# Taking 61 unread TensorE products out of a fused two-layer transformer kernel

## The chip, the cores and the metric

The kernel runs on one core of one Trainium2 chip. The time is the device time of one launch in microseconds (us), from the first to the last instruction with what the launch itself adds; smaller is better. TensorE (PE in the profile) multiplies, VectorE (DVE) and ScalarE (ACT) work on rows and on what PE left in PSUM, GpSimd (POOL) does further elementwise work, SyncE (SP) starts the transfers.

## The reference

Two pre-norm transformer layers over `x` of shape (2, 512, 512), all in float32. In each step the output of a block is added to `x`:

```python
x = x + attn0(layernorm(x), Wq, Wk, Wv, Wo)      # 32 heads of 16, 8 key/value heads, rotary, causal
x = x + ffn0(layernorm(x), w1q, ..., b2)         # silu(gate) * up, tiled weights plus rank-2 terms, 1376 hidden
x = x + attn1(layernorm(x), wq, wk, wv, wo)      # 32 heads of 128, 8 key/value heads, rotary, causal
x = x + ffn1(layernorm(x), w_gate_up, w_down)    # silu(gate) * up, 1376 hidden
```

An attention block is

```python
scores = einsum('bhqd,bhkd->bhqk', q, k_h) / sqrt(HEAD_DIM)
attn = softmax(where(causal, min, scores))
out = einsum('bhqk,bhkd->bhqd', attn, v_h) reshaped @ Wo
```

## The kernel before

**Tiles.** The 1024 tokens are eight tiles of 128. Float32 factors are split into a high and a low part (`_hi`, `_lo`); a product is then three passes on PE (high by high, low by high, high by low), and the splitting is work for ACT (high part), and DVE or POOL (low part).

**Stages.** Each stage is a block in which every engine has its own instruction list, and between blocks all engines meet at a barrier. The stages run in the order `project0`, `attend0`, `feed_forward0`, `attention1` and `feed_forward1`. The order inside a stage is written out by hand as the sequence of calls in the function of each engine, and semaphores tie the lists together. Engines take their lists strictly in that order.

**`project0`** (until about 57.9 us) normalizes the rows and projects them to queries, keys and values. DVE makes normalized rows (`ln.rows`, L140), PE turns them with four transposes of 128x128 (`ln.turn`, L186), ACT copies the high part (`ln.high`, L170), DVE makes the low part (`ln.low`, L153), and then PE multiplies with the weights: `high_passes` (L1058, L1059) and `low_pass` (L1064), into `qbank` (512 columns) and `kvbank` (256 columns). Tiles 0 and 1 are taken together, weight piece by weight piece; from tile 2 on PE takes one tile after the other. DVE rotates queries and keys out of the banks (L975 and those after it).

**`attend0`** runs eight units of four query tiles. In a unit PE turns keys (`turn_keys`, L1382) and queries (`turn_queries`, L1398), makes scores (`scores`, L1418 for one head per bank, L1425 and L1427 for more), DVE takes row maxima (L1754, L244), then PE makes the scores once more in turned form with the maximum taken off (`turned_scores`, L1442 to L1450), ACT takes the exponential (L1976) and the high part, POOL the low part (L2179), and PE weighs the values. The first unit has no earlier unit beside it, so that PE waits for ACT and DVE more often than later.

**`attention1`** opens with projections of unit 0 while DVE still makes the last normalized rows; the rows of tiles 2 and 3 are turned at the end of that opening (L186), and then the scores of unit 0 start (`scores`, by `three`, L365 to L367).

**The unread products.** `keep_busy` (L234) puts `count` products of 128x128 by 128x512 in bf16 on PE. They go to a bank of PSUM whose content nobody reads before it is overwritten, and they raise no semaphore. There are ten calls with 61 products in all: 12 at the start of `project0` (behind a clearing of the tile `idle` by DVE), 8 before the key and value half of tile 2, 9 at its end; 4, 3, 3 and 3 in the first unit of `attend0`, ahead of the scores of each query tile; 5 at the end of `feed_forward0` (`warm`, behind the wait for all of `prodded`), which is the border in front of the second attention; and 7 and 7 around the turning of tiles 2 and 3 in `attention1`.

Of the kernel before, what the change touches and what calls it, by code (L numbers as in the profile page):

```python
# [15 lines left out]
BF16 = mybir.dt.bfloat16  # L16
# [4 lines left out]
P = 128  # L21
B, T, D = 2, 512, 512
# [202 lines left out]
def load_feed_forward_piece(sp, m, inp, s, p):  # L225
# [5 lines left out]
    sp.dma_start(feed_forward_piece(m.raw, s, p), src).then_inc(m.loaded[(3 * s + p) % NRAW], 16)  # L231

def keep_busy(nc, rows, bank, count):  # L234

    for _ in range(count):
        nc.tensor.matmul(bank[:, :].rearrange("p (h n) -> p h n", n=P), rows[:, :],
                         rows[:, :].unsqueeze(1).to_broadcast([P, 512 // P, P]), start=True, stop=True)

# [7 lines left out]
def attention1(nc, m, inp, fresh, ahead):  # L247
# [14 lines left out]
    with ExitStack() as ctx:  # L262
        sb = lambda n, shape, dt=F32: ctx.enter_context(nc.sbuf_tensor(f"a1_{n}", shape, dt))
        ps = lambda n: ctx.enter_context(nc.psum_tensor(f"a1_{n}", [P, 512], F32))
        sem = lambda n: ctx.enter_context(nc.semaphore(f"a1_{n}"))
# [15 lines left out]
        cbank = ps("cbank")  # L281
# [81 lines left out]
        def _(pe):  # L363
# [104 lines left out]
            for u in range(-1, 2 * NG):  # L468
# [44 lines left out]
                if u < 0 and done:  # L513
                    keep_busy(nc, m.ident_b, cbank, 7)
                    ln.turn(pe, 2)
                    ln.turn(pe, 3)
                    keep_busy(nc, m.ident_b, cbank, 7)
                if now:
# [477 lines left out]
def project0(nc, m, inp, fresh):  # L996
# [11 lines left out]
    with ExitStack() as ctx:  # L1008
        sb = lambda n, shape, dt=F32: ctx.enter_context(nc.sbuf_tensor(f"p0_{n}", shape, dt))
# [7 lines left out]
        rot_b = m.rot_b  # L1017
        idle = sb("idle", [P, P], BF16)
        ln_rows = m.head[:, 0:QT, :, :].rearrange("p t h n -> p (t h n)")[:, 0:LayerNorm.RING * D]
# [5 lines left out]
            "w_hi_done", "w_ready", "v_read", "v_ready", "made", "q_rotated", "k_rotated", "summed", "hi_done", "q_ready", "k_ready"))  # L1025
        cast, wo_loaded, wo_hi_done, idle_set = sem("cast"), sem("wo_loaded"), sem("wo_hi_done"), sem("idle_set")
        block = ctx.enter_context(nc.Block())
# [26 lines left out]
        def _(pe):  # L1054
# [11 lines left out]
            halves = ((qbank, slice(0, QW)), (kvbank, slice(QW, W)))  # L1066
            pe.wait_ge(idle_set, 1)
            keep_busy(nc, idle, qbank[2], 12)
            ln.turn(pe, 0)
# [23 lines left out]
            for t in range(2, NT):  # L1093
                ln.wait(pe, t + 1)
                for bank, cols in halves:
                    if t == 2 and bank is kvbank:
                        keep_busy(nc, idle, ln.bank[(t + 2) % len(ln.bank)], 8)
                    if bank is kvbank:
                        pe.wait_ge(v_ready, t - 1)
                    elif t >= 3:  # L1100
                        pe.wait_ge(q_rotated, t - 2)
                    for k in range(KT):
                        high_passes(t, bank, cols, k)
                        last = low_pass(t, bank, cols, k)
                    last.then_inc(made, 1)
                if t + 2 < NT:
                    ln.turn(pe, t + 2)
            keep_busy(nc, idle, ln.bank[0], 9)

# [43 lines left out]
        def _(dve):  # L1153
# [9 lines left out]

            nc.vector.memset(idle[:, :], 0.0).then_inc(idle_set, 1)
            ln.variances(dve, 0)
# [86 lines left out]
def attend0(nc, m, inp):  # L1252
# [31 lines left out]
    with ExitStack() as ctx:  # L1284
# [65 lines left out]
        def _(pe):  # L1350
# [50 lines left out]
            def scores(u, i, x, bank):  # L1401
# [3 lines left out]
                out = claim_score()  # L1405
                if u == 0 and x == 0 and bank == 0:
                    keep_busy(nc, m.ident_b, out, 4 if i == 0 else 3)
                if x == 0 and bank == 0:
# [836 lines left out]
def feed_forward0(nc, m, inp, ahead):  # L2245
# [9 lines left out]
    with ExitStack() as ctx:  # L2255
# [412 lines left out]
        def _(pe):  # L2668
# [105 lines left out]

            def warm():

                pe.wait_ge(prodded, NM * B)
                keep_busy(nc, m.ident_b, ubank, 5)

            down_rank(0)  # L2780
# [136 lines left out]
            down_and_finish()  # L2917
            warm()

# [700 lines left out]
```

## Time and profile before

| | us |
|---|---|
| median of 3 runs | 1345.95 |
| lowest and highest | 1344.69, 1347.98 |
| the profiled execution, its own time | 1345.09 |
| its span, first to last instruction | 1343.3 |
| PE busy in it | 1308.2 |
| DVE, ACT, POOL busy in it | 1037.2, 706.3, 698.3 |

All rows are of the profiled execution. It takes 1345.09 us, 0.86 us below the median, and 1.8 us of it lie outside the span. A line number is that of kernel.py. In a timeline row stand the start, the duration of what is merged in the row, engine, line and operation, output and inputs, and, in brackets, how long the engine was idle just before and what ended that.
### The profile page before, as it was taken

The numbers are of one execution on the slowest core, as the hardware profiler recorded it, in microseconds if no ns is written. First come the engines' busy times: TensorE is split into PE (matmuls) and PEld (weight loads), VectorE is DVE, ScalarE is ACT, GpSimd is POOL, SyncE is SP. The second block draws the span as 40 slices with busy tenths as digits, with TensorE's granted clock in tenths as the row PEclk, the third lists the DMA queues.
The fourth block names the chain that finished last, engine by engine and source line by source line (L and its number), as shares of the span: only waits on it lengthen the run. The fifth ranks groups of instructions, "written<-read, shape, count | busy, mean of one in ns | idle before, by whom it ended". The sixth has DMA issues, their size and how long they took to land. (4 is left out here: it accounts for less than half of the span.)

```text
span 1343.3 us, 20439 instructions
## 1 busy us (share of the span) xinstructions
PE 1308.2 (97%) x6773; PEld 1065.4 (79%) x6773; DVE 1037.2 (77%) x2432; ACT 706.3 (53%) x1550; POOL 698.3 (52%) x643
## 2 busy tenths in 40 slices
PE   8899999999998999999999999999999999899999
PEld 5667777776776888888888888888888887688877
DVE  7989898877588797787778777877877788765553
ACT  3488887775454454545535444544545455444433
POOL 5689997784444542443344335425424433166643
PEclk9999999999999999999999999999999999999999
DMA  4100000101102110111101101101101010112222
GB/s 149 33 10 5 9 5 5 36 17 56 40 8 72 40 39 17 32 32 29 35 17 32 40 9 32 48 9 40 32 17 36 20 29 20 40 47 54 61 70 84
DMA packets 61848, 47.23 MB, mean 35 GB/s; under 512 B 12912, under 2 KB 51184, under 8 KB 61488
## 3 DMA queue, kind: packets, MB, share of 16 engines
q1 hardware_dynamic: 61744, 45.92, 11.6%
q8 instruction: 55, 0.90, 0.3%
q14 instruction: 49, 0.40, 0.1%
HBM read 41.69 MB, written 2.10 MB: 33 GB/s over the span
## 5 line engine op out<-in xcount | busy, mean ns | idle before, releaser
L2179 POOL TENSOR_TENSOR a_p_lo<-a_prob,a_p_hi 128x512 fp32r<-128x512 f32 (+1 forms) x160 | 187.5, 1198 | 23.2 <-ACT a_p_hi L1986 22.2
L738 ACT ACTIVATE a_pt_hi<-a_ring 128x512 fp32r<-128x512 f32 x160 | 94.0, 597 | 163.3 <-PE a_ring L422 163.3
L244 DVE CUSTOM_DVE_ANT_0 a_score<-a_score,mask_w 128x512 f32<-128x512 f32 (+3 forms) x344 | 174.5, 549 | 6.7 <-PE a_score L1418 4.1
L896 POOL TENSOR_TENSOR a_rot_a<-a_rot_a,a_rot_b 128x512 f32<-128x512 f32 x79 | 102.5, 1298 | 145.9 <-DVE a_rot_b L600 145.9
L729 ACT ACTIVATE a_prob<-a_score,a_nmax 128x128 f32<-128x128 f32 (+3 forms) x256 | 132.2, 530 | 57.8 <-DVE a_nmax L244 57.7
L365 PE MATMUL a_xo<-h_hi,w_both 128*128 128x512 f32 x384 | 150.5, 392 | 1.9 <-DVE a_rot_b L600 1.5
L367 PE MATMUL a_xo<-h_hi,w_both 128*128 128x512 f32 x384 | 150.3, 391 | 0.0
L366 PE MATMUL a_xo<-h_lo,w_both 128*128 128x512 f32 x384 | 149.5, 389 | 0.0
L901 POOL TENSOR_TENSOR a_p_lo<-a_rot_a,a_p_hi 128x512 fp32r<-128x512 f32 x79 | 102.4, 1297 | 65.7 <-ACT a_p_hi L755 65.7
L580 DVE TENSOR_TENSOR a_pt_lo<-a_ring,a_pt_hi 128x512 fp32r<-128x512 f32 x160 | 108.6, 687 | 32.1 <-ACT a_pt_hi L738 31.2
L574 DVE TENSOR_SCALAR a_prob<-a_prob,a_rinv 128x128 f32<-128x128 f32 (+3 forms) x256 | 107.9, 464 | 4.8
L906 POOL TENSOR_TENSOR w_both<-raw,w_both 128x512 fp32r<-128x512 f32 x45 | 59.4, 1320 | 86.2 <-ACT w_both L766 86.2
L755 ACT ACTIVATE a_p_hi<-a_rot_a 128x512 fp32r<-128x512 f32 x79 | 49.8, 630 | 103.3 <-POOL a_rot_a L896 103.2
L365 PE MATMUL a_xo<-a_wo_hi,a_c_hi 128*128 128x512 f32 x256 | 102.7, 401 | 1.4 <-DVE a_c_lo L585 1.4
L911 POOL TENSOR_TENSOR a_wo_lo<-raw,a_wo_hi 128x512 fp32r<-128x512 f32 x32 | 42.8, 1349 | 116.5 <-ACT a_wo_hi L780 116.5
L1976 ACT ACTIVATE a_prob<-a_turned 128x512 f32<-128x512 f32 (+1 forms) x160 | 87.4, 550 | 25.8 <-POOL a_p_lo L2179 13.7
L367 PE MATMUL a_xo<-a_wo_hi,a_c_lo 128*128 128x512 f32 x256 | 100.4, 392 | 0.0
L366 PE MATMUL a_xo<-a_wo_lo,a_c_hi 128*128 128x512 f32 x256 | 100.0, 390 | 0.0
L422 PE MATMUL a_ring<-ident,a_prob 128*128 128x128 f32 x640 | 93.6, 272 | 1.7 <-DVE a_pt_lo L580 1.4
L422 PEld LDWEIGHTS a_ring<-ident,a_prob 128*128 128x128 f32 x640 | 77.8, 140 | 19.0 <-DVE a_prob L574 1.9
L1986 ACT ACTIVATE a_p_hi<-a_prob 128x512 fp32r<-128x512 f32 (+1 forms) x160 | 88.8, 584 | 5.6 <-PE a_cbank L1464 4.0
L365 PE MATMUL a_score<-a_p_hi 128*128 128x128 f32 (+3 forms) x256 | 87.5, 342 | 2.9 <-ACT a_prob L729 2.0
(467 smaller groups left out, 3705.2 us busy)
## 6 DMA issues: line engine op xcount, KB each, us to landing
raw<-in_L_attn_wq SPq DMA_DIRECT2D x32, 256.0 KB, 2.8
raw<-in_L_attn_wo SPq DMA_DIRECT2D x32, 256.0 KB, 2.6
raw<-in_L_gate_up_t SPq DMA_DIRECT2D x20, 256.0 KB, 3.1
raw<-in_L_down_t SPq DMA_DIRECT2D x20, 256.0 KB, 2.8
raw<-in_L_attn_wk SPq DMA_DIRECT2D x8, 256.0 KB, 2.9
raw<-in_L_attn_wv SPq DMA_DIRECT2D x8, 256.0 KB, 2.9
out<-x SPq DMA_DIRECT2D x8, 256.0 KB, 2.4
x<-in_L_attn_x SPq DMA_DIRECT2D x3, 512.0 KB, 7.5
```

Source lines behind the costliest of these rows:

```text
L244: return nc.vector.tensor_tensor_reduce(scores, scores, m.mask_w[:, T - n:T], -1.0, LARGE, ALU.add, ALU.min, to)
L365: nc.tensor.matmul(out, l_hi, r_hi, start=start, stop=False)
L366: nc.tensor.matmul(out, l_hi, r_lo, start=False, stop=False)
L367: return nc.tensor.matmul(out, l_lo, r_hi, start=False, stop=stop)
L422: last = nc.tensor.transpose(ring[n % 2][:, h * P:(h + 1) * P], prob[i % 2][:, h, j * P:(j + 1) * P], m.ident[:, :])
L574: last = nc.vector.tensor_scalar(pr, pr, rinv[:, i % 2, h:h + 1], None, ALU.mult)
L580: nc.vector.tensor_tensor(pt_lo[:, n % NPT, :], ring[n % 2][:, :], pt_hi[:, n % NPT, :].bitcast(F32), ALU.subtract).then_inc(ring_read, 1)
L729: nc.scalar.activation(prob[i % 2][:, h, 0:n], score[e % NS][:, (h % per) * n:(h % per + 1) * n], ACT.Exp, bias=nmax[:, i % 2, h:h + 1], s ...
L738: nc.scalar.activation(pt_hi[:, n % NPT, :], ring[n % 2][:, :], ACT.Copy).then_inc(pt_hi_done, 1)
L896: nc.gpsimd.tensor_tensor(of_a, of_a, of_b, ALU.add).then_inc(summed, 1)
L901: nc.gpsimd.tensor_tensor(p_lo[:, u % 2, c, :], products(u, c)[0], p_hi[:, u % 2, c, :].bitcast(F32), ALU.subtract).then_inc(p_ready, 1)
L2179: nc.gpsimd.tensor_tensor(p_lo[:, mm % NP, 0:n], prob[:, mm % NE, 0:n], p_hi[:, mm % NP, 0:n].bitcast(F32), ALU.subtract).then_inc(p_ready, 1)
```

## The change

All ten calls of `keep_busy` go, with the function, the tile `idle`, its clearing on DVE, the semaphore `idle_set` with its wait, and `warm` with its wait for `prodded`. All other instructions stay in their order. The list of PE has 61 products and their weight loads less.

```diff
-def keep_busy(nc, rows, bank, count):
-
-    for _ in range(count):
-        nc.tensor.matmul(bank[:, :].rearrange("p (h n) -> p h n", n=P), rows[:, :],
-                         rows[:, :].unsqueeze(1).to_broadcast([P, 512 // P, P]), start=True, stop=True)
...
@@ attention1, tensor
                 if u < 0 and done:
-                    keep_busy(nc, m.ident_b, cbank, 7)
                     ln.turn(pe, 2)
                     ln.turn(pe, 3)
-                    keep_busy(nc, m.ident_b, cbank, 7)
@@ project0
-        idle = sb("idle", [P, P], BF16)
...
-            pe.wait_ge(idle_set, 1)
-            keep_busy(nc, idle, qbank[2], 12)
             ln.turn(pe, 0)
             ln.turn(pe, 1)
...
                 for bank, cols in halves:
-                    if t == 2 and bank is kvbank:
-                        keep_busy(nc, idle, ln.bank[(t + 2) % len(ln.bank)], 8)
                     if bank is kvbank:
                         pe.wait_ge(v_ready, t - 1)
...
                 if t + 2 < NT:
                     ln.turn(pe, t + 2)
-            keep_busy(nc, idle, ln.bank[0], 9)
...
-            nc.vector.memset(idle[:, :], 0.0).then_inc(idle_set, 1)
@@ attend0, scores
                 out = claim_score()
-                if u == 0 and x == 0 and bank == 0:
-                    keep_busy(nc, m.ident_b, out, 4 if i == 0 else 3)
                 if x == 0 and bank == 0:
                     pe.wait_ge(q_read, QT * u + i + 1)
@@ feed_forward0, tensor
-            def warm():
-
-                pe.wait_ge(prodded, NM * B)
-                keep_busy(nc, m.ident_b, ubank, 5)
-
...
             down_and_finish()
-            warm()
```

PE's list from the end of `project0` into the first unit of `attend0`, before (`p0_` and `a0_` are names of the two stages; `hbank`, `qkbank` take turned keys and queries, `score0`, `shared`, `score2` the scores):

```order
L237 MATMUL p0_turned0<-p0_idle 128x512 x9
L1008 UNCONDITIONAL_BRANCH
L1349 UNCONDITIONAL_BRANCH
L1382 MATMUL a0_hbank<-ident,f_hi 128x128 x2
L1382 MATMUL a0_hbank<-ident,f_lo 128x128 x2
L1398 MATMUL a0_qkbank<-ident,h_hi 128x128 x4
L237 MATMUL a0_score0<-ident_b 128x512 x4
L1425 MATMUL a0_score0<-a0_k_rows,a0_q_rows 128x256 x2
```

The same place in the list after:

```order
L1054 MATMUL p0_kvbank1<-p0_w_lo,h0_hi 128x256
L999 UNCONDITIONAL_BRANCH
L1333 UNCONDITIONAL_BRANCH
L1366 MATMUL a0_hbank<-ident,f_hi 128x128 x2
L1366 MATMUL a0_hbank<-ident,f_lo 128x128 x2
L1382 MATMUL a0_qkbank<-ident,h_hi 128x128 x4
L1407 MATMUL a0_score0<-a0_k_rows,a0_q_rows 128x256 x2
```

The last projection now stands directly ahead of the barrier and the turned queries directly ahead of the first scores; nothing else moved but the line numbers.

PE's list at the end of the opening of `attention1`, before (`xo1` is the last projection of the opening, `score2` and `score0` first take turned rows, then scores):

```order
L367 MATMUL a1_xo1<-h_hi,w_both 128x512
L237 MATMUL a1_cbank<-ident_b 128x512 x7
L186 MATMUL a1_score2<-ident,a1_prob1 128x128 x4
L186 MATMUL a1_score0<-ident,a1_prob1 128x128 x4
L237 MATMUL a1_cbank<-ident_b 128x512 x7
L365 MATMUL a1_score0<-a1_p_hi 128x128
```

And after:

```order
L360 MATMUL a1_xo1<-h_hi,w_both 128x512
L186 MATMUL a1_score2<-ident,a1_prob1 128x128 x4
L186 MATMUL a1_score0<-ident,a1_prob1 128x128 x4
L358 MATMUL a1_score0<-a1_p_hi 128x128
```

Between the last projection and the first scores only the eight transposes are left.

## Rows read from the trace of the kernel before

**Rows 1.** The profile page, part 1: busy time, share of the span, instructions.
```profile
PE 1308.2 (97%) x6773; PEld 1065.4 (79%) x6773; DVE 1037.2 (77%) x2432; ACT 706.3 (53%) x1550; POOL 698.3 (52%) x643
```

**Rows 2.** Instructions of L237: duration ns min/median/max, first and last start us.
```profile
L237 PE MATMUL p_turned<-p_idle x17: 379/379/390, 22.6 to 55.7; 128*128 128x512 bf16 x17
...
L237 PE MATMUL p_qbank<-p_idle x12: 609/634/634, 1.0 to 5.7; 128*128 128x512 bf16 x12
```

**Rows 3.** Stretches: length, busy PE PEld DVE ACT POOL, PEclk, DMA share, GB/s.
```profile
24.00:27.00 3.00, 1.05 (x8) 0.58 (x6) 3.00 (x10) 0.00 (x0) 1.22 (x1) 1.00 0.01 3
27.00:30.00 3.00, 3.00 (x16) 2.90 (x15) 3.00 (x9) 2.05 (x4) 1.94 (x4) 0.52 0.00 0
...
54.00:57.00 3.00, 2.04 (x10) 0.71 (x9) 2.94 (x10) 1.53 (x3) 0.87 (x2) 1.00 0.00 0
...
314.00:317.00 3.00, 1.26 (x5) 0.74 (x6) 2.80 (x8) 1.85 (x5) 0.24 (x1) 1.00 0.49 184
317.00:320.00 3.00, 3.00 (x9) 2.17 (x10) 1.98 (x4) 0.95 (x2) 0.48 (x1) 0.54 0.00 0
```

**Rows 4.** Timeline of PE, `project0`, from its first turned rows.
```profile
7.20 1.06 PE L186 MATMUL p_turned<-ident,head 128*128 128x128 f32 x8 [0.90 <-DVE head L140]
9.34 0.47 PE L1058 MATMUL p_qbank<-p_w_hi,h_hi 128*128 128x512 f32 x1 [1.07 <-ACT p_w_hi L1122]
...
16.77 0.66 PE L186 MATMUL p_turned<-ident,head 128*128 128x128 f32 x4 [0.48 <-DVE head L140]
...
26.42 0.38 PE L1058 MATMUL p_kvbank<-p_w_hi,h_hi 128*128 128x256 f32 x1 [1.95 <-DVE vw L1203]
```

**Rows 5.** Timeline of PE at the lower clock.
```profile
28.37 0.41 PE L1064 MATMUL p_kvbank<-p_w_lo,h_hi 128*128 128x256 f32 x1
28.58 1.06 PE L186 MATMUL p_turned<-ident,head 128*128 128x128 f32 x4
```

**Rows 6.** Timeline of DVE, `project0`.
```profile
9.71 0.69 DVE L153 TENSOR_TENSOR h_lo<-p_turned,h_hi 128x512 fp32r<-128x512 f32 x1 [0.53 <-ACT h_hi L170]
...
18.91 0.69 DVE L153 TENSOR_TENSOR h_lo<-p_turned,h_hi 128x512 fp32r<-128x512 f32 x1
...
24.36 0.68 DVE L975 TENSOR_TENSOR p_rot_a<-p_qbank,mask_w 128x512 f32<-128x512 f32 x1
```

**Rows 7.** Timeline of PE, first unit of `attend0`.
```profile
57.89 0.41 PE L1382 MATMUL a_hbank<-ident,f_hi 128*128 128x128 f32 x2 [1.85 <-PEq L1008]
...
60.07 0.47 PE L1425 MATMUL a_score<-a_k_rows,a_q_rows 128*128 128x256 f32 x2 [0.25 <-DVE a_k_rows L1766]
...
61.07 0.60 PE L1398 MATMUL a_qkbank<-ident,h_hi 128*128 128x128 f32 x4
...
69.70 0.36 PE L1448 MATMUL a_turned<-a_q_max,a_k_both 128*128 128x256 f32 x1 [1.22 <-DMA a_k_both<-a_k_rows]
```

**Rows 8.** Timeline of DVE, first unit of `attend0`.
```profile
63.02 0.69 DVE L1754 TENSOR_REDUCE a_nmax<-a_score 128x2 f32<-128x512 f32 x1 [0.92 <-PE a_score L1427]
...
70.73 0.57 DVE L244 CUSTOM_DVE_ANT_0 a_score<-a_score,mask_w 128x384 f32<-128x384 f32 x1 [0.64 <-PE a_score L1418]
```

**Rows 9.** Timeline of PE around the unread products of `attention1`.
```profile
421.44 0.60 PE L186 MATMUL a_score<-ident,a_prob 128*128 128x128 f32 x4
...
425.79 0.30 PE L365 MATMUL a_score<-a_p_hi 128*128 128x128 f32 x1 [0.95 <-DVE h_lo L153]
...
428.50 0.28 PE L367 MATMUL a_score<-a_p_hi,a_p_lo 128*128 128x256 f32 x1
430.05 0.44 PE L365 MATMUL a_score<-a_p_hi 128*128 128x384 f32 x1 [1.26 <-ACT a_prob L729]
```

**Rows 10.** Timeline of DVE behind the first scores of `attention1`.
```profile
427.35 0.30 DVE L244 CUSTOM_DVE_ANT_0 a_score<-a_score,mask_w 128x128 f32<-128x128 f32 x1 [1.70 <-PE a_score L367]
```

**Rows 11.** Timeline of DVE and PE at the border before `attention1`.
```profile
399.81 0.68 DVE L2545 TENSOR_TENSOR x<-f_out,x 128x512 f32<-128x512 f32 x1
...
400.81 0.47 PE L365 MATMUL a_xo<-h_hi,w_both 128*128 128x512 f32 x1 [0.32 <-PEq L2255]
```

More of the change, by code:

```diff
@@ L1025, in project0 @@
             "w_hi_done", "w_ready", "v_read", "v_ready", "made", "q_rotated", "k_rotated", "summed", "hi_done", "q_ready", "k_ready"))
-        cast, wo_loaded, wo_hi_done, idle_set = sem("cast"), sem("wo_loaded"), sem("wo_hi_done"), sem("idle_set")
+        cast, wo_loaded, wo_hi_done = sem("cast"), sem("wo_loaded"), sem("wo_hi_done")
         block = ctx.enter_context(nc.Block())
```

## The prediction

> **What bounds the kernel now.** I read the page's busy times first: PE is busy for 97% of the span, DVE for 77% [rows 1]. Over the whole kernel PE is the bound, and 61 products less look like a gain. Next I read where the 61 products stand, then the idle time behind each group, then the granted clock around them, because a product that nobody reads can act on the time in two ways only: by what it takes from PE, and by what it does to PE's clock. At their places PE is not the bound. Behind the 12 products of the start PE waits for DVE's rows, 0.90 us [rows 4]; behind the 8 it waits 1.95 us for DVE [rows 4]; behind the 9 it waits 1.85 us at the barrier [rows 7]; behind the first four of the first attention it waits 0.25 us, behind the second seven of the second attention 0.95 us [rows 7, 9].
>
> **Price of a product, and of the lower clock.** The products of the start last 634 ns against 379 ns later [rows 2], and their starts lie (5.7 - 1.0) / 11 = 0.43 us apart. So PE is at 1.2 GHz there, though the record shows 1.00 before its first change. The eight transposes behind them cost 0.11 us each (1.06 us for 8, less the tail), which is the higher level; four transposes at the lower one take the same 1.06 us, 0.21 us each [rows 4, 5]. A product of 256 columns starts 0.21 us before the next instruction at the lower clock [rows 5], while the 24 score products from 425.79 to 428.50 take 2.71 / 23 = 0.12 us each at the higher one [rows 9]. So what PE does costs 1.8 to 2 times as much at the lower clock. When it falls: after 1.05 us of busy PE in the slice 24 to 27 it is 0.52 in the next, after 1.26 us in 314 to 317 it is 0.54; after 2.04 us in 54 to 57, nearly all of it unread products, it stays [rows 3].
>
> **The change part by part.**
>
> *Direct saving: 0.* 12 x 0.43 and 49 products of at most 0.38 us come out of waits that last longer than they do. Only the first seven in `attention1` stand directly in front of needed work, the transposes at 421.44, which show no idle time before them [rows 9]; but the first scores at 425.79 waited for DVE's low part [rows 9], which comes after later links of that chain. Bounds 0 and -1.5 us (seven starts at some 0.21 us); I take 0.
>
> *Start, 12 products: +1.0 us.* PE now idles to 7.20 and meets its first real work at 1.2 GHz. The first four transposes take 0.4 us more, and DVE's and PE's next steps shift by that. Then comes a block that is dense from 9.34 to 16.77 but for 0.48 us before the next transposes [rows 4]. With the 12 products the clock rose between 5.7 and 7.2, that is 4.7 to 6.2 us after the first of them [rows 2, 4]; after the fall at 27 it was low for nearly the slice of 3 us, with PE full [rows 3]. I take 4.4 us of low clock from 9.7 on (bounds 2.8 and 6.2), half of which is lost: 2.2 us (1.4 to 3.1). The transposes of 16.77 then come 0.4 + 2.2 - 0.2 (small waits inside) - 0.48 = 1.9 us later. They reach DVE through ACT; DVE's low part at 18.91 had no idle time before it [rows 6], and by the durations of the turn (0.66) and of ACT's copy (about 0.6, as DVE's own 0.69) the copy was ready near 18.1, so 0.85 us are absorbed: +1.05, taken as 1.0. The lower bound is what DVE is pushed by the late first transposes, 0.4, since it waited for them at 9.71 [rows 6]. The upper one, with 3.1 us lost, is 2.0. From 24.36 on DVE is full, 3.00 of 3.00 us in both slices [rows 3], so what it is late stays to the barrier at 57.9.
>
> *Tile 2, 8 products: 0.* PE idles from about 22.8 to 26.42. But the clock fell there before as well, with the 8 products in place [rows 3], and DVE was full all the while. 0 to +0.3 us.
>
> *End of the projection (9) and first unit (13): +2.0 us.* Without the 9, PE is idle from about 54.0 to 57.89 [rows 3, 7], 3.9 us, longer than the stretches before either fall. The clock is then low at 57.89 or falls shortly behind it, and the 13 products that made the first unit dense are gone too. On the chain to DVE's maximum at 63.02, which waited 0.92 us for PE [rows 8], stand: four turned keys (+0.4), two score banks from 60.07 to 61.07 (+0.85, with 1.00 us at the higher clock), four turned queries (+0.4), and a bank of 768 columns, three eighths of those two (+0.35). That is +2.0 us at 63.02. Until 69.70 further banks and turns would add about 1.2 us more, but at 69.70 PE waited 1.22 us for a transfer and DVE 0.64 us at 70.73 [rows 7, 8]. That transfer is itself late by no more than the turned keys, 0.4. So +2.0 us leave the first unit if the clock is back by about 65 to 68. Bounds +1.0 (back early, both waits absorb) and +3.5.
>
> *Border, 5 products: 0.* DVE's last addition runs to 399.81 + 0.68 = 400.49, and both engines start behind the barrier at 400.81 [rows 11]. DVE's addition alone keeps it there. PE is idle 1.4 us at most, between dense stretches. 0 to +0.2 us.
>
> *Second attention, 14 products: +1.7 us.* Between the last projection, before 420, and the scores at 425.79 PE has only eight transposes left, less than 1 us in nearly 6. The clock falls, and the scores run at 1.2 GHz. The block of 24 goes from 0.12 to 0.21 us each: the first 12 finish 1.1 us later, which DVE feels at once, as it waited for them 1.70 us [rows 10], and the last 12 finish 2.2 us later, of which 1.26 us lay idle behind them [rows 9]. DVE's work on the second half is late by about 1.9 us, PE's next product by 1.2 (the exponentials it waits for are that late). Between the two I take 1.7, bounds +0.6 (clock back within the block) and +2.3.
>
> The first 12 of the block have 128 columns, and no row here has such a product at 1.2 GHz; the nearest, transposes of 128 columns, doubled. The Trainium skill, TensorE: Matmul & The Clock Gate, section Back-to-back issue gap, gives the columns over 1.2 GHz for the gap, 107 ns for 128 of them, which is no more than they take now; by it this term would be 0.6 us instead of 1.7.
>
> **Sum.** 1.0 + 0 + 2.0 + 0 + 1.7 = +4.7 us. Against the profiled execution that is 1345.09 + 4.7 = 1349.8; it lies 0.86 below the median of the runs, which gives 1345.95 + 4.7 = 1350.6 us, +0.35%. The bounds of all terms together are +2.0 (without the -1.5 above) and 2.0 + 0.3 + 3.5 + 0.2 + 2.3 = +8.3.
>
> **The rivals.**
>
> *The slack takes most of it.* Each shift meets waits: 0.48 and 0.85 us in the projection, 1.22 and 0.64 in the first unit, 1.26 in the second attention. For it speaks that the terms end at 0.4, 1.0 and 0.6 then; against it that DVE, which is full from 24 on, has none itself. 1347.9 us.
>
> *The clock stays low through the first unit.* What is left there is sparse and to a large part transposes: 8 of the first instructions, 4 before each tile. If these don't bring the clock back, PE goes on at 1.2 GHz until the unit becomes dense at about 75. PE then loses another 4 to 7 us of its work from 68 to 75 less some waits, about +3.5 more: 1354 us. For it speaks that the slices that kept the clock did so on unread products [rows 3]; against it that at half the rate the same work fills twice the time. The Trainium skill, TensorE: Matmul & The Clock Gate, section Part 4: PE-mode transpose, says that transposes don't count as a busy PE in the same way; it would lead to this rival. No row here separates it: in 27 to 30 the clock came back on products with four transposes among them.
>
> *The clock doesn't fall.* The same work without the groups keeps it, as 2.04 us did in 54 to 57. Then nothing changes, 1345.9 us. Against it: in the two long gaps nothing but the groups was there.
>
> *Faster.* The seven products ahead of 421.44 are the only ones in front of needed work with no wait between. If the low part that the scores at 425.79 wait for hangs on those transposes, they come up to 1.5 us earlier and the scores with them; it decides if the clock holds or the 24 scores gain less than they lose. 1344.5 us. Against it: they come behind further work of DVE, and the loss by the clock is larger.
>
> **How the numbers follow.** The forecast has 0.46, the slack 0.24, the low clock through the first unit 0.19, no fall 0.07, faster 0.04. A measurement of this kernel can tell about 0.3%, 4.0 us, from no change. The forecast's own range of 1349 to 1352 lies two thirds above 1350.0: slower 0.31 + 0.19 = 0.50, faster 0.04, the same 0.46. The range reaches from the middle between no fall and slack, 1346.9, to a little above the third case, 1355.
>
> **What would show it.** In the profile after: products of 512 columns at 0.43 us between starts from 9.7 to about 14; PEclk near 0.5 in a slice between 56 and 66, and again between 423 and 431; the barrier of 57.87 at about 58.8; DVE's maximum of 63.02 at about 66 and the transfer wait at 69.70 gone; the first scores of `attention1` the same distance behind the border, 25 us, but their 24 products in about 5 us instead of 2.7. The forecast is wrong if PEclk stays 1.00 from 54 to 70, if DVE's first rotation of 24.36 doesn't move, or if the distance from the border to the steady units of `attention1` is unchanged.

## The result, and the profile after

| | before | after |
|---|---|---|
| median, us | 1345.32 (1343.96 to 1347.98, 8 runs) | 1349.67 (1346.40 to 1351.15, 8 runs) |
| profiled execution, own time | 1345.09 | 1348.98 |
| its span | 1343.3 | 1347.2 |
| mean granted clock of PE | 0.997 | 0.992 |

The kernel is slower by the ratio 1.0025, with a 95% interval of 1.0016 to 1.0035. The medians lie 4.35 us apart, the spans of the two profiled executions 3.9 us. The forecast was +4.7. The change stands at the bound of 0.3%: the interval rules out that nothing changed, but not that the loss is under 0.3%. (Three executions in the experiments were disturbed and are left out of all medians, one without the 9 products at 2154.07 us and two of the kernel with 26 more at 3290.92 and 1451.73 us; the first two were the profiled ones, so that both kernels were profiled a second time.)

The page, part 1, of the kernel after, which answers to [rows 1]:

```profile
PE 1300.4 (97%) x6712; PEld 1065.8 (79%) x6712; DVE 1037.8 (77%) x2431; ACT 705.6 (52%) x1550; POOL 697.0 (52%) x643
```

PE has 7.8 us less to do, and the span is 3.9 us longer. A busy share says nothing of where PE can afford to be idle.

Timeline of PE, kernel after, at the places of [rows 4, 7, 9, 11]:

```profile
7.08 1.94 PE L186 MATMUL p_turned<-ident,head 128*128 128x128 f32 x8 [7.08 <-DVE head L140]
9.67 0.77 PE L1048 MATMUL p_qbank<-p_w_hi,h_hi 128*128 128x512 f32 x1 [0.65 <-ACT p_w_hi L1107]
...
13.65 0.63 PE L1048 MATMUL p_qbank<-p_w_hi,h_hi 128*128 128x512 f32 x1
14.07 0.46 PE L1049 MATMUL p_qbank<-p_w_hi,h_lo 128*128 128x512 f32 x1
...
14.61 0.40 PE L1048 MATMUL p_qbank<-p_w_hi,h_hi 128*128 128x512 f32 x1
14.85 0.40 PE L1049 MATMUL p_qbank<-p_w_hi,h_lo 128*128 128x512 f32 x1
...
18.09 0.60 PE L186 MATMUL p_turned<-ident,head 128*128 128x128 f32 x4
...
58.12 0.41 PE L1366 MATMUL a_hbank<-ident,f_hi 128*128 128x128 f32 x2 [3.80 <-PEq L999]
...
72.11 0.28 PE L1430 MATMUL a_turned<-a_q_max,a_k_both 128*128 128x256 f32 x1
...
403.15 0.47 PE L358 MATMUL a_xo<-h_hi,w_both 128*128 128x512 f32 x1 [1.42 <-PEq L2237]
...
422.31 0.60 PE L186 MATMUL a_score<-ident,a_prob 128*128 128x128 f32 x4
...
428.17 0.45 PE L358 MATMUL a_score<-a_p_hi 128*128 128x128 f32 x1 [2.46 <-DVE h_lo L153]
428.41 0.41 PE L359 MATMUL a_score<-a_p_lo,a_p_hi 128*128 128x128 f32 x1
...
430.12 0.41 PE L358 MATMUL a_score<-a_p_hi 128*128 128x128 f32 x1
430.33 0.41 PE L359 MATMUL a_score<-a_p_lo,a_p_hi 128*128 128x128 f32 x1
...
433.21 0.41 PE L360 MATMUL a_score<-a_p_hi,a_p_lo 128*128 128x256 f32 x1
433.69 0.59 PE L358 MATMUL a_score<-a_p_hi 128*128 128x384 f32 x1
...
435.73 0.66 PE L415 MATMUL a_ring<-ident,a_prob 128*128 128x128 f32 x4 [0.66 <-DVE a_prob L565]
```

Timeline of DVE, kernel after, at the places of [rows 6, 8, 10, 11]:

```profile
19.43 0.69 DVE L153 TENSOR_TENSOR h_lo<-p_turned,h_hi 128x512 fp32r<-128x512 f32 x1 [0.27 <-ACT h_hi L170]
...
23.93 0.16 DVE L114 TENSOR_TENSOR n_rstd<-n_y 128x2 f32<-128x2 f32 x1
24.12 0.55 DVE L140 TENSOR_SCALAR head<-x,n_mv,n_rstd 128x512 f32<-128x512 f32 x1
24.59 0.68 DVE L966 TENSOR_TENSOR p_rot_a<-p_qbank,mask_w 128x512 f32<-128x512 f32 x1
...
65.08 0.69 DVE L1736 TENSOR_REDUCE a_nmax<-a_score 128x2 f32<-128x512 f32 x1 [1.88 <-PE a_score L1409]
...
402.15 0.68 DVE L2527 TENSOR_TENSOR x<-f_out,x 128x512 f32<-128x512 f32 x1
...
431.00 0.30 DVE L237 CUSTOM_DVE_ANT_0 a_score<-a_score,mask_w 128x128 f32<-128x128 f32 x1 [2.96 <-PE a_score L360]
```

Stretches of the kernel after (length; busy PE, PEld, DVE, ACT, POOL; PEclk; DMA share; GB/s), which answer to [rows 3]:

```profile
54.00:57.00 3.00, 0.32 (x3) 0.12 (x1) 2.94 (x9) 1.53 (x3) 1.10 (x3) 1.00 0.00 0
...
59.00:62.00 3.00, 2.30 (x10) 1.63 (x9) 1.59 (x3) 0.60 (x1) 2.90 (x4) 0.50 0.63 115
62.00:65.00 3.00, 2.31 (x9) 1.41 (x8) 1.01 (x2) 0.60 (x1) 0.41 (x2) 0.50 0.76 142
65.00:68.00 3.00, 3.00 (x13) 2.08 (x12) 2.76 (x5) 0.00 (x0) 0.00 (x0) 0.50 0.58 109
68.00:71.00 3.00, 1.71 (x8) 1.02 (x7) 1.50 (x4) 2.20 (x4) 1.44 (x4) 0.86 0.18 44
...
430.00:433.00 3.00, 3.00 (x15) 3.00 (x15) 1.72 (x11) 0.86 (x5) 0.00 (x0) 0.50 0.00 0
433.00:436.00 3.00, 2.28 (x12) 1.71 (x12) 2.48 (x14) 2.98 (x13) 0.00 (x0) 0.83 0.00 0
```

How to read them together: take one instruction in both timelines and subtract its starts. I did so for all PE instructions but the unread products, which are the same 6,712 in every kernel of this study. The table has that shift at seven places, named by their time in the profile before, and the stretches in which the trace records a lower clock (start and length). The column 445 stands for all of 445 to 1136, in which no kernel's shift changes by more than 0.05 us.

| kernel | 24 | 58 | 85 | 400 | 426 | 445 | 1340 | lower clock at |
|---|---|---|---|---|---|---|---|---|
| before | 0 | 0 | 0 | 0 | 0 | 0 | 0 | 27.1+3.4, 317.3+3.4 |
| after | +1.31 | +0.23 | +2.91 | +2.34 | +2.38 | +4.61 | +3.89 | 27.9+3.4, 58.6+10.2, 427.2+6.8 |
| after, another execution | +1.87 | +0.79 | +4.95 | +3.44 | +3.61 | +5.82 | +5.84 | 59.7+17.1, 428.3+6.8 |
| without the 9 and the 13 | +0.41 | +0.31 | +0.83 | +0.41 | +0.47 | +0.50 | -0.22 | 9.1+3.4, 36.4+3.4, 60.3+3.4 |
| without the 13 | +0.77 | +0.70 | +1.22 | +0.88 | +0.99 | +1.00 | +0.97 | 9.5+3.4, 36.8+3.4, 60.7+3.4 |
| without the 9 | +0.28 | +0.23 | +0.20 | -0.06 | -0.08 | -0.06 | -0.76 | 9.1+3.4, 36.4+3.4 |
| 9 and 13 as transposes | +0.68 | +0.93 | +2.48 | +2.45 | +2.33 | +2.36 | +1.67 | 9.3+3.4, 36.6+3.4, 70.7+3.4, 319.9+3.4 |
| without the 12 | +1.30 | +1.13 | +2.58 | +2.19 | +2.18 | +2.21 | +1.46 | 36.8+3.4, 71.0+3.4 |
| without the 8 and the 5 | +2.40 | +1.62 | +1.57 | +0.39 | +0.37 | +0.40 | -0.31 | 8.8+6.8, 29.3+3.4 |
| without the 14 | +0.30 | +0.42 | +0.37 | +0.02 | +0.01 | +2.22 | +1.53 | 35.5+3.4, 424.7+6.8 |
| lean | +0.51 | +0.06 | +0.05 | +0.33 | +0.50 | +0.52 | +0.58 | 26.2+3.4, 316.3+3.4 |
| 26 more | +0.17 | +0.13 | -0.03 | -0.30 | -0.26 | -0.26 | -0.99 | none |

(The last microseconds of a launch, where PE is done, are left out of the last column.) In the kernel after, the loss is +0.23 up to the barrier at 57.9, +2.68 in the first unit of `attend0`, 0 at the border, and +2.2 at the start of the second attention: 5.1 us. Two losses that the profiled execution of before had by itself come off: at 317, where its clock fell [rows 3] (-0.67 between 312 and 400), and near 1140 (-0.7). With 0.1 us picked up between 85 and 312 that makes 3.85, and the spans differ by 3.9.

The second one is a wait in the kernel before, at a granted clock of 1.00 (timeline of PE, before):

```profile
1140.59 0.63 PE L422 MATMUL a_ring<-ident,a_prob 128*128 128x128 f32 x4 [0.96 <-DVE a_pt_lo L580]
```

In the kernel after there is a shorter one of another kind (timeline of PE, after):

```profile
1145.02 0.47 PE L358 MATMUL a_cbank<-a_pt_hi,a_p_hi 128*128 128x512 f32 x1 [0.36 <-DVE a_c_lo L576]
```

Both kernels have the same code there. In the table the wait of 0.96 us is kept where the last two shifts agree (the second execution of after, without the 13, lean) and gone in the other eight; it doesn't follow the change. Its cause stays open.

### The profile page after: what moved, and what is told of

It reads as the page before. It is cut to its first block and busy times, and to the rows that moved or that the text cites. A ratio compares the mean times of both kernels' runs of the same rounds, so it can differ in the third digit from the quotient of the medians.

```text
span 1347.2 us, 20318 instructions
## 1 busy us (share of the span) xinstructions
PE 1300.4 (97%) x6712; PEld 1065.8 (79%) x6712; DVE 1037.8 (77%) x2431; ACT 705.6 (52%) x1550; POOL 697.0 (52%) x643
## 5 line engine op out<-in xcount | busy, mean ns | idle before, releaser
L237 DVE CUSTOM_DVE_ANT_0 a_score<-a_score,mask_w 128x512 f32<-128x512 f32 (+3 forms) x344 | 174.5, 548 | 9.0 <-PE a_score L360 3.6
```

The costliest lines, as they stand in the source:

```text
L237: return nc.vector.tensor_tensor_reduce(scores, scores, m.mask_w[:, T - n:T], -1.0, LARGE, ALU.add, ALU.min, to)
```

## The experiments

The theory: the products act through PE's clock alone, and what each group is worth is the work that would run at 1.2 GHz without it, less the slack behind that work. The first rival: slack takes most of it, or the clock does not fall. The second: only matrix products hold the clock, so that the first unit, with its many transposes, stays slow. All kernels start from the kernel before, unless said otherwise; the numbers in a diff are counts of products.

### One group at a time

**Without the 12 of the start.**

```diff
-            keep_busy(nc, idle, qbank[2], 12)
```

> The kernel before without the 12 products at the start. Theory (the shift is absorbed between 19 and 24 us, as the changed kernel's trace shows): first dense products at 0.43 us from 9.7 to about 14, DVE's low part of tile 2 late by 0.3 to 0.6, but DVE's first rotation late by 0.2 at most: 1345.5 us. Rival (my step of the prediction): rotation late by 1.0, 1346.3.

Measured: 1344.92 us (1344.22 to 1346.55, 11 runs), ratio 1.0000 (0.9992 to 1.0009). The median agrees with the theory that the shift is absorbed, the profiled execution does not: PE is 1.30 us late at 24, and DVE's rows near 24 are 0.84 us late (timeline of DVE, kernel without the 12, against 23.90 before), where the theory allowed 0.2 and the rival said 1.0.

```profile
24.74 0.55 DVE L140 TENSOR_SCALAR head<-x,n_mv,n_rstd 128x512 f32<-128x512 f32 x1 [0.35 <-DVE n_rstd L114]
```

All of that and 0.3 us more stand at the barrier (+1.13). It was the slowest of the 11 executions, at 1346.55. The rest of its +2.58 at 85, 1.45 us, comes from a fall of the clock at 71.0, inside the first unit, with all 13 products in place (stretches, kernel without the 12):

```profile
69.00:72.00 3.00, 1.82 (x8) 1.14 (x7) 2.23 (x9) 0.44 (x2) 0.00 (x1) 0.83 0.18 44
72.00:75.00 3.00, 3.00 (x13) 2.15 (x12) 1.25 (x4) 1.88 (x4) 0.66 (x3) 0.60 0.01 3
```

**Without the 8 of tile 2 and the 5 of the border.**

```diff
-                    if t == 2 and bank is kvbank:
-                        keep_busy(nc, idle, ln.bank[(t + 2) % len(ln.bank)], 8)
...
-                keep_busy(nc, m.ident_b, ubank, 5)
```

> The kernel before without the 8 products in tile 2 of the projection and the 5 at the border in front of the second attention. Theory: nothing moves, PEclk falls near 27 as before and stays 1.00 around 400, 1345.3 us. Rival: a fall of the clock behind the border costs 1 us or more, 1346.5.

Measured: 1345.30 us (1343.56 to 1347.72, 11 runs), ratio 1.0002 (0.9993 to 1.0010). No cost by the median, as forecast, and none at the border: the shift is +0.42 at 380, +0.39 at 400, behind the border, and +0.40 at 445. The +1.62 at 58 come from the start. This execution had the clock low from 8.8 to 15.6 with the 12 products ahead of it, and DVE was 1.6 us late from 18.91 on, before the place of the 8; 1.1 us of it go between 312 and 380, mostly where the profile before had its own fall. Stretches, kernel without the 8 and the 5:

```profile
8.00:11.00 3.00, 1.84 (x7) 1.65 (x8) 1.82 (x7) 1.98 (x4) 2.45 (x2) 0.64 1.03 387
11.00:14.00 3.00, 2.87 (x10) 2.19 (x9) 2.59 (x7) 1.57 (x3) 2.47 (x3) 0.50 1.09 372
```

Four other profiles with the 12 in place (at 9.1 twice, at 9.3 and at 9.5) show such a fall too; those of before and of the kernel without the 14 show none. So the 12 warm PE up, but often don't keep it warm through the wait behind them. Executions with the 12 lose at the start as well, and dropping them takes away less than I had reckoned.

**Without the 9 and the 13.**

```diff
-            keep_busy(nc, idle, ln.bank[0], 9)
...
-                if u == 0 and x == 0 and bank == 0:
-                    keep_busy(nc, m.ident_b, out, 4 if i == 0 else 3)
```

> The kernel before without the 9 products at the end of the projection and the 13 in the first unit of the first attention; all else as before. Theory (the loss comes from PE's clock, group by group): PEclk near 0.5 from about 58 to 68, the first unit 2.7 us longer as in the changed kernel (steps there shifted by +0.2 ahead of it and +2.9 behind it), 1348.0 us. Rival (the groups hold the clock only together, or the projection's late end matters): less than 1 us, 1346.

Measured: 1347.66 us (1344.80 to 1349.05, 11 runs) against 1345.21, +2.45, ratio 1.0014 (1.0006 to 1.0023). The profiled execution was the second fastest of the 11, at 1344.90, and it shows why (stretches, kernel without the 9 and the 13):

```profile
60.00:63.00 3.00, 2.63 (x10) 2.11 (x10) 1.45 (x3) 0.00 (x0) 1.99 (x3) 0.55 0.77 142
63.00:66.00 3.00, 2.31 (x14) 1.34 (x12) 1.53 (x4) 0.60 (x1) 0.41 (x2) 0.88 0.72 138
66.00:69.00 3.00, 1.74 (x10) 1.17 (x9) 2.71 (x6) 2.27 (x4) 0.93 (x3) 1.00 0.46 88
```

The clock was low for 3.4 us only, from 60.3. PE's steps are 1.7 us late from 64 on, and behind the wait for the transfer at 69.70 [rows 7] only 0.33: that wait took up the rest, as I had reckoned for a clock that is back early. The unit costs 0.5 us then. The runs spread over 4.2 us, from no loss to nearly that of the kernel after, and the dearer ones had a lower mean granted clock: 0.996 and 0.997 in the two fastest, 0.993 and 0.992 in the two slowest (1348.98 and 1349.05).

**Without the 9 alone, and without the 13 alone.**

> The kernel before without the 9 products at the end of the projection, the 13 of the first unit kept. Theory (each gap lets the clock fall by itself): PE idle for 3.9 us ahead of the first unit, PEclk near 0.5 somewhere in 57 to 63, but the 13 products bring it back after some 3.4 us: +1.2 us, 1346.4. Rival (only the sparse unit matters): 1345.2, no fall.

> The kernel before without the 13 products of the first unit, the 9 at the projection's end kept. Theory: the clock holds to 58 and can fall anywhere in the sparse unit behind it, and it comes back late: +1.5 us, 1346.7. Rival (only the gap at the border matters): 1345.2, PEclk 1.00 from 54 to 75.

> The kernel before without the 9 products at the projection's end once more, one look, as its first profile fell in a disturbed execution. Theory: PEclk near 0.5 for about 3.4 us from somewhere in 57 to 62, the first unit 0.5 to 1.5 us longer, 1346.0. Rival (the 13 hold the clock by themselves): PEclk 1.00, 1345.3.

Measured: without the 9, 1345.90 us (11 runs) against 1345.38, ratio 1.0002 (0.9993 to 1.0010), and in the second profile (1344.33 us) the clock holds from 54 to 78. Without the 13, 1346.06 us (1343.68 to 1347.41, 12 runs), the same ratio and interval, with a fall at 60.7 for 3.4 us that costs 0.5. Stretches of the kernel without the 9:

```profile
54.00:57.00 3.00, 1.03 (x9) 0.83 (x7) 2.94 (x9) 1.53 (x3) 1.11 (x3) 1.00 0.00 0
57.00:60.00 3.00, 1.88 (x12) 1.22 (x12) 2.47 (x8) 0.60 (x1) 1.51 (x3) 1.00 0.13 23
```

PE is busy for 1.03 us of these first three and the clock holds, so an idle stretch at the end of the projection needn't bring it down. Each group alone is worth +0.5 or +0.7 by medians, neither of which can be told from nothing; both together are +2.45. So they seem to cover for each other, though the intervals don't settle it, and my term, one for both, could be tested only as a whole.

**Without the 14 of the second attention.**

```diff
-                    keep_busy(nc, m.ident_b, cbank, 7)
                     ln.turn(pe, 2)
                     ln.turn(pe, 3)
-                    keep_busy(nc, m.ident_b, cbank, 7)
```

> The kernel before without the 7 and 7 products around the turning of tiles 2 and 3 in the second attention. Theory: PEclk near 0.5 for 3 to 7 us from about 424 on, the 24 score products at 0.21 us each, +2.2 us behind it, 1347.5 us. Rival (freeing the way to the transposes gives back a part): turn of tile 2 up to 1.5 us earlier and the first scores earlier than before, 1345 to 1346.

Measured: 1347.19 us (1345.41 to 1349.93, 12 runs) against 1345.21, +1.98, ratio 1.0015 (1.0006 to 1.0023). Timeline of PE, kernel without the 14:

```profile
419.94 0.60 PE L186 MATMUL a_score<-ident,a_prob 128*128 128x128 f32 x4
422.72 0.63 PE L186 MATMUL a_score<-ident,a_prob 128*128 128x128 f32 x4 [2.18 <-DVE h_lo L153]
425.80 0.45 PE L365 MATMUL a_score<-a_p_hi 128*128 128x128 f32 x1 [2.46 <-DVE h_lo L153]
426.04 0.41 PE L366 MATMUL a_score<-a_p_lo,a_p_hi 128*128 128x128 f32 x1
```

The first transposes come 1.50 us earlier than in [rows 9] (421.44), and the first scores at the same time (425.79 there): the seven products stood before needed work, and still cost nothing. From the scores on the shift rises to +2.2 and stays.

The four parts add up by medians: -0.3 (the 12), +0.1 (8 and 5), +2.45 (9 and 13), +2.0 (14), together +4.2 us against 4.35 for the whole change.

The granted clock of all executions, profiled or not, goes the same way. Its mean is 0.997 in the 91 executions of before that were run beside the experiments, 0.995 without the 9 and 13 and without the 14, and 0.992 in the eight of the kernel after. Within the 91 of before, the 33 at 0.997 have a median of 1344.74 us and the 35 at 0.996 one of 1345.79.

### Does a transpose keep the clock up?

Here every product of the 9 and the 13 is replaced by two unread transposes.

```diff
+def keep_turning(nc, m, bank, count):
+
+    for _ in range(2 * count):
+        nc.tensor.transpose(bank[:, 0:P], m.ident[:, :], m.ident[:, :])
...
-            keep_busy(nc, idle, ln.bank[0], 9)
+            keep_turning(nc, m, ln.bank[0], 9)
...
-                    keep_busy(nc, m.ident_b, out, 4 if i == 0 else 3)
+                    keep_turning(nc, m, out, 4 if i == 0 else 3)
```

> The kernel before with each of the 9 and the 13 products replaced by two float32 transposes of the identity (0.11 us each, the same time on PE). Theory (a busy PE holds its clock, whatever it does): as before, 1345.2, PEclk 1.00 from 54 to 75. Rival (transposes don't hold it, which the Trainium skill, TensorE: Matmul & The Clock Gate, section Part 4: PE-mode transpose, says): as without the 22 products, 1347.5, PEclk near 0.5 in 56 to 68.

Measured: 1345.60 us (1343.87 to 1346.75, 12 runs) against 1345.38, ratio 0.9998 (0.9990 to 1.0007), where leaving both groups out gave +2.45 us; the mean granted clock of the 12 runs is 0.997, as before, where it was 0.995 without the groups. Stretches of the kernel with transposes:

```profile
54.00:57.00 3.00, 3.00 (x28) 2.96 (x27) 2.94 (x8) 1.53 (x3) 1.81 (x3) 1.00 0.00 0
57.00:60.00 3.00, 1.88 (x18) 1.67 (x17) 2.50 (x8) 0.08 (x1) 0.83 (x2) 1.00 0.00 0
...
69.00:72.00 3.00, 1.70 (x5) 1.20 (x6) 2.01 (x7) 0.21 (x2) 0.00 (x0) 0.79 0.18 44
```

The clock is at its higher level from 54 to 70.7. The fall at 70.7 is that of the kernel without the 12 at 71.0, with the products in place, and costs nearly the same (+1.55 and +1.45 from 58 to 85). Here float32 transposes held the clock as the bf16 products did. The Trainium skill, TensorE: Matmul & The Clock Gate, section Part 4: PE-mode transpose, says that transposes don't count as a busy PE in the same way; this kernel, at a granted clock of 1.00 up to 70.7 us, doesn't bear that out.

### The change once more

> The changed kernel once more, one look. The kernels of this study show that the clock steps at other moments in each execution. Theory (no execution of the changed kernel escapes): low in 56 to 68 and again in 424 to 434, first unit +1.5 to +3, second attention +1.5 to +2.3, whatever the moment. Rival (the first trace was one of the dear ones): one of the two stages costs under 0.5.

Measured: 1350.92 us, span 1349.1. Up to 58 and in the second attention it is the profile after within 0.6 us. In the first unit the clock stayed low for 17.1 us instead of 10.2 (stretches, second execution of after):

```profile
66.00:69.00 3.00, 3.00 (x12) 1.91 (x10) 2.84 (x5) 0.00 (x0) 0.00 (x0) 0.50 0.51 97
...
72.00:75.00 3.00, 3.00 (x13) 2.69 (x12) 2.77 (x10) 0.78 (x2) 0.00 (x0) 0.50 0.00 0
```

That is the rival in which the clock stays low through the first unit. With it, the price of the unit (the shift from 58 to 85) can be read against the length of the lower clock inside the unit:

| lower clock within 58 to 85 | executions | price of the unit, us |
|---|---|---|
| none | without the 9; lean; 26 more | -0.03, -0.01, -0.16 |
| 3.4 us from 60.3 or 60.7 | without 9 and 13; without 13 | +0.52, +0.52 |
| 3.4 us from 70.7 or 71.0 | transposes; without the 12 | +1.55, +1.45 |
| 10.2 us from 58.6 | after | +2.68 |
| 17.1 us from 59.7 | after, another execution | +4.16 |

Equal code gives +2.68 or +4.16, and unequal code gives +0.52 twice. The 3.4 us near 60 are cheap since the transfer at 69.70 is waited for anyway; near 71 nothing stands behind that absorbs them.

### Fewer, and more

**Lean**: the 12, the 8 and the 5 go, with the tile `idle`, its clearing and its semaphore; the 9 become 18 transposes; the 13 and the 14 stay.

```diff
-        idle = sb("idle", [P, P], BF16)
-            pe.wait_ge(idle_set, 1)
-            keep_busy(nc, idle, qbank[2], 12)
-                    if t == 2 and bank is kvbank:
-                        keep_busy(nc, idle, ln.bank[(t + 2) % len(ln.bank)], 8)
-            keep_busy(nc, idle, ln.bank[0], 9)
+            keep_turning(nc, m, ln.bank[0], 9)
-            nc.vector.memset(idle[:, :], 0.0).then_inc(idle_set, 1)
-                keep_busy(nc, m.ident_b, ubank, 5)
```

> The kernel before without the 12, the 8 and the 5 products, without the tile idle, its clearing on DVE and its semaphore; the 9 at the projection's end replaced by 18 transposes of the identity; the 13 and the 14 kept. Theory (what pays are the 9, 13 and 14 alone, and transposes do for products): 1345.3, as before, within 0.3 us; and DVE's pause of 0.33 us ahead of its last rows near 23.9, which every kernel with the clearing shows and the changed one does not, is gone. Rival (the start group is worth the 1.0 us that the prediction gave it): 1346.3.

Measured: 1344.47 us (1343.26 to 1346.39, 11 runs) against 1344.71, ratio 0.9995 (0.9985 to 1.0004). All that the change loses lies in the groups that stayed, one of them in another form. The profile also separates the start. Timeline of DVE, before:

```profile
23.41 0.16 DVE L114 TENSOR_TENSOR n_rstd<-n_y 128x2 f32<-128x2 f32 x1
23.90 0.55 DVE L140 TENSOR_SCALAR head<-x,n_mv,n_rstd 128x512 f32<-128x512 f32 x1 [0.33 <-DVE n_rstd L114]
```

Timeline of DVE, lean:

```profile
23.75 0.16 DVE L114 TENSOR_TENSOR n_rstd<-n_y 128x2 f32<-128x2 f32 x1
23.95 0.55 DVE L140 TENSOR_SCALAR head<-x,n_mv,n_rstd 128x512 f32<-128x512 f32 x1
```

DVE is 0.34 us late at L114 and 0.05 at L140: before, it paused for 0.33 us between the two. The pause, 0.33 to 0.35 us, is there in every kernel that keeps the clearing of `idle` on DVE, also in that without the 12 products, and missing in lean and in both executions of after, which have that one DVE instruction less ahead of it.

**26 more** (87 in all; the expectations below say 23, but the products of the edit add up to 26): 14 in place of the 12, 4 behind the turned rows of the start, 5 before the turned scores of `attend0`'s first unit, 7 in `feed_forward0` where the clock fell at 317, and in `attention1` 10 in place of the second 7 and 5 more before the next scores.

```diff
-            keep_busy(nc, idle, qbank[2], 12)
+            keep_busy(nc, idle, qbank[2], 14)
...
+            keep_busy(nc, idle, qbank[2], 4)
...
+                if mm == 0:
+                    keep_busy(nc, m.ident_b, turned[0], 5)
...
+            keep_busy(nc, m.ident_b, out[QT - 1], 7)
...
-                    keep_busy(nc, m.ident_b, cbank, 7)
+                    keep_busy(nc, m.ident_b, cbank, 10)
...
+                    if u < 0 and done:
+                        keep_busy(nc, m.ident_b, cbank, 5)
```

> The kernel before with 23 more unread products in waits of PE: 14 for 12 and 4 more behind the turned rows at the start, 5 ahead of the first turned scores of the first attention (where PE waits 1.2 us for a transfer), 7 ahead of the second gate and up product of the first feed-forward (where PE waits 1.7 us and the clock fell near 317), 10 for 7 and 5 more in the second attention. Theory (falls of the clock in single executions of the kernel before cost about 1 us on average): 1344.3 us, PEclk 1.00 around 10, 71 and 317, and less spread between executions. Rival (before already holds what matters, and more products delay PE): 1345.5 or more.

> The kernel with 23 more unread products once more, as its first profile fell in a disturbed execution. Theory: 1344.6 again, 0.7 us under the kernel before, and a trace with PEclk 1.00 at 9, 71 and 317. Rival (its gain was chance): 1345.3.

Measured: 1344.67 us (10 runs) against 1345.38, and again 1343.52 (1343.23 to 1345.15, 11 runs) against 1344.71, ratios 0.9991 and 0.9992 (0.9983 to 1.0000 both times). Of the second, the profile has no lower clock until PE is done. Stretches, 26 more:

```profile
69.00:72.00 3.00, 3.00 (x19) 1.76 (x17) 2.47 (x9) 1.32 (x3) 0.00 (x0) 1.00 0.05 11
...
317.00:320.00 3.00, 2.59 (x13) 1.89 (x14) 2.02 (x4) 1.56 (x3) 1.05 (x1) 1.00 0.00 0
```

Both differences, 0.7 and 1.2 us, favour it, and both intervals reach to 1.0000, so that in neither is the gain told from nothing, and it is no more than 0.17%. 1343.52 is the lowest median of all kernels here.

## Why the prediction was right or wrong

The sum was right, +4.7 us against +4.35 by medians, and the time of 1350.6 lies 0.9 us above the measured 1349.67. Its parts erred both ways, the start too high by 0.8 (profile) to 1.3 us (medians), the first unit and the second attention each too low by 0.3 to 0.7. That these nearly cancel is luck.

- **Direct saving, 0: right.** 7.8 us of busy time went, none of it from the path. The seven products ahead of 421.44 were the case where it could have gone otherwise. Without them the transposes come 1.50 us earlier, the full end of my bound, and the scores do not move.
- **Start, +1.0: mis-sized; the step that failed is what the late turned rows cost behind DVE.** The first half held: products of 512 columns 0.42 us apart from 9.67 until 14.07, 0.24 from 14.61, so 4.4 us of lower clock, the value taken. But PE was late by 1.32 us at the transposes of tile 2 (18.09 against 16.77), not 1.9: the products cost 1.8 times as much, not twice, and the waits inside the block were larger than the 0.2 I had put. DVE was late by 0.52 (19.43 against 18.91), and the lost pause of 0.33 us ahead of L140 gave most of that back, so that 0.23 were left, below my lower bound of 0.4. That an instruction taken from DVE could be worth anything was not weighed. In the other execution of after 0.80 were left, without the 12 alone 0.84, in lean 0.05: the term is right in size for some executions. What it left out is that the kernel before pays at the same place, in the executions whose clock falls near 9 in spite of the 12; DVE's rows near 24 came up to 1.6 us late there. By medians the 12 are worth nothing.
- **Tile 2 and border, 0 each: right**, both in the sum and in the place where DVE covers it (402.15 + 0.68 = 402.83, and PE starts at 403.15, the same 0.32 us behind it as in [rows 11]).
- **First unit, +2.0: the mechanism was right, the size low.** DVE's maximum came at 65.08, 2.06 us after [rows 8], 1.83 of it from the unit; the wait for the transfer at 69.70 was gone, and +2.68 us left the unit. PE was 3.8 us late ahead of that wait, which took 1.4 of them. I had let the clock come back by 65 to 68; it came back at 68.8, and in the other execution at 76.8.
- **Second attention, +1.7: the size low.** The shift rises by 2.2 us. The block of 24 took 5.04 us from first to last start (428.17 to 433.21), not 2.71. DVE's maximum of the first half came 1.27 us later than the upstream shift of 2.38 explains, PE's next product at 433.69 1.26, but the end of the block 2.33. I took a value between PE's 1.2 and DVE's 1.9; the end of the block decided, through DVE: its maxima wait for the last products, its next work on `a_prob` is late with them, and PE's turn at 435.73 waits 0.66 us for that, 2.2 us later than upstream explains (431.17 before). The products of 128 columns, for which I had no row at the lower clock, start 0.21 us apart at 430.12 and 0.24 at 428.17. The Trainium skill, TensorE: Matmul & The Clock Gate, section Back-to-back issue gap, gives the columns over 1.2 GHz, an estimate of 107 ns for 128 of them. The measurement decides; by the page the term would have been 0.6.
- **What I left out:** the profile before had losses of its own, a fall at 317 and the wait at 1140, 1.4 us together. I took its span as a clean base. Both belong to single executions and not to the change.

Of the rivals, slack was real at two places, but the loss outran it. The transfer at 69.70 took 1.4 us and still left +2.68; the wait behind the 24 scores took 1.1 us of PE's delay, and DVE's later work brought it back. The clock that stays low through the first unit occurred in one of the two executions of after, for 17 us. The unit cost 4.16 us there, 2.2 more than my term and not the 3.5 more that I had worked out; the transfer took 1.3 us of it, and where the rest went was not followed. The reason given for it, that transposes don't hold the clock, fell with the experiment. So forecast and this rival are not two theories but two executions of one kernel, and the runs of after spread over 4.8 us. Faster by earlier transposes did not occur: the transposes were earlier, the scores hung on DVE.

Why the clock stayed low for 10 and 17 us with all groups gone, and for 3.4 us with only the 9 and the 13 gone, was not tried further. With two profiles of after and one of the other it may be chance: that one was the second fastest of its 11, and the mean granted clock of its slowest runs, 0.992 and 0.993, is as low as that of most runs of after (0.990 to 0.994).

## What to carry to other kernels

An instruction without a reader can earn its place: ask of unread work on TensorE what the granted clock is in the slices behind it, and what needed work falls into them. Price it as that work's extra time at the lower clock, less the waits it runs into before the next full engine; where such waits follow, or where DVE alone holds a barrier, the products are worth nothing (25 of the 61 here), and where a dependent burst follows a sparse stretch, they are worth about 2 us each time. Judge it by medians of ten or more runs, as one profile shows one of several courses that the clock takes.

## What the runs showed of the hardware

- The clock falls at other moments in each execution of nearly the same code: near 9, 27, 36, 60, 71 or 317 us, or not at all. At 54 to 57, 1.03 us of busy PE in 3 us went without a fall, while [rows 3] had one after 1.05.
- Unread float32 transposes held the clock from 54 to 70.7 us as well as bf16 products.
- At 1.2 GHz, products of 128 and of 256 columns cost about the same, 0.21 to 0.24 us and 0.21 us from start to start, while those of 512 cost 0.42.
- A pause of 0.33 us on DVE between two of its own instructions vanished when one clearing was taken out of its list more than 20 us earlier. What it is was not tried.
- Runs of the kernel with 87 unread products scattered less (1343.23 to 1345.15, mean granted clock 0.997 to 1.000) than those of before beside them (1343.49 to 1347.48, 0.994 to 0.999). So a part of the spread of the times goes with the clock.
